# Moving the B/C row refill by two steps and changing an interleave ratio from 2:2 to 3:2 in a state-space plus ternary feed-forward layer

## The diff under test

The refill for state n+1 is emitted at channel step 0 of state n and no longer at step 2; the refill for the next chunk stays at step 226 (state 14, channel step 2). In the down projection the interleave takes three items of the main stream and two of the secondary per round, and no longer two and two.

```diff
@@ post_scan
                 if sc == 0 and i == 0:
                     yield lambda: emit_bc(0)
-                if q == 2 and n + 1 < 16:
+                if q == 0 and n + 1 < 16:
                     yield lambda n=n: emit_bc(g0 + n + 1)
                 if i == 226 and sc + 1 < NSC:
                     yield lambda: emit_bc(g0 + 16)
@@ down projection
     for g in range(NT // 2):
         sec = _chain(iter(f2_out(g - 1)) if g > 0 else iter(()),
                      iter(f2_a(g + 1)) if g + 1 < NT // 2 else iter(()))
-        _zipf(iter(f2_mm(g)), sec, 2, 2)
+        _zipf(iter(f2_mm(g)), sec, 3, 2)
```

## What the kernel has to compute

```python
xn = _layernorm(x)
x = x + mamba(xn) + ffn(xn)

# mamba, d_inner 2048, 16 states, chunks of 256 tokens, state reset per chunk
xc, res = split(xn @ W_in.T + b_in)
u = silu(causal_conv3(xc) + conv_b)
dlt, Bm, Cm = split(u @ W_x.T, [64, 80])
delta = softplus(dlt @ W_dt.T + b_dt)
dA  = exp(delta * A)                 # per channel and state
dBu = delta * Bm * u
h_t = dA_t * h_{t-1} + dBu_t
y   = sum_over_states(h_t * Cm_t) * silu(res)
out = y @ W_out.T + b_out

# ffn, hidden 1024, inner 4096: activations rounded to 8 bits, weights to -1/0/1
gate = silu(bitlinear(xn, w_gate)); up = bitlinear(xn, w_up)
return bitlinear(gate * up, w_down)
```

## Where the time went without the edit

| what | value |
|---|---|
| median of the timed runs | 5156.73 us (5155.15 to 5158.3) |
| profiled execution, its own time | 5158.92 us |
| span of its slowest core (core 3) | 5157.4 us; the cores 5131.1 to 5157.4 us |
| VectorE busy | 3799.7 us (74%) |
| ScalarE busy | 1857.9 us (36%) |
| TensorE matmul busy | 1596.0 us (31%) |
| DMA | 378.41 MB, mean 73 GB/s |
| granted TensorE clock, mean of core 3 | 0.663 |

### Its profile

One profiled execution on the slowest core, in us unless ns is written; L12 is line 12 of the kernel. 1 busy time (PEld: TensorE's weight loads), 2 busy tenths in 40 slices (PEclk: granted clock), 3 DMA queues, 4 the chain that ended last, 5 costly groups with the idle time before them and its releaser, 6 DMA issues.

```text
span 5157.4 us, 47083 instructions; the slowest of 8 cores (5131.1 to 5157.4 us)
## 1 busy us (share of the span) xinstructions
PE 1596.0 (31%) x7308; PEld 807.6 (16%) x7308; DVE 3799.7 (74%) x10735; ACT 1857.9 (36%) x4106; POOL 150.9 (3%) x252
## 2 busy tenths in 40 slices
PE   0134110500331041114113211411100178886766
PEld 0122000300120020002002100200000023333332
DVE  3426888888888888888888888888888666763231
ACT  1335434343443534434332432433232122324342
POOL 0100000000000000000000000000000000000000
PEclk9996555755665575556556555655555689998998
DMA  7542002400410240023002100300100243321666
GB/s 242 171 117 70 0 13 78 127 0 29 135 54 0 90 127 1 16 95 98 0 0 87 32 0 13 106 1 0 49 0 0 78 130 110 120 87 42 210 210 195
DMA packets 311056, 378.41 MB, mean 73 GB/s; under 512 B 15522, under 2 KB 253218, under 8 KB 308644
## 3 DMA queue, kind: packets, MB, share of 16 engines
q1 hardware_dynamic: 282532, 266.34, 17.3%
q0 software_dynamic: 26496, 96.48, 5.5%
q10 hardware_dynamic: 1728, 12.58, 0.8%
HBM read 329.22 MB, written 46.14 MB: 73 GB/s over the span
## 4 chain that ended last, share of the span: by engine, by line
DVE 39%; issue 20%; PE 16%; DMA 12%; ACT 11%; DVEq 1%; ACTq 0%; SPq 0%; POOL 0%; POOLq 0%
DVE hbuf L677 12%; DVE dbub L670 6%; DVE ypb L699 4%; ACT dAb L661 4%; DVE ypb L695 3%; DMA wdqt<-s_wdq 3%; PE psBC L640 2%; PE psG L940 2%; DVE yA L702 2%; PE psU L940 2%; PE psBC L647 2%; DVE pa L691 2%; DMA wo_buf<-s_woutT 2%; DMA s_xnfm<-trev 1%; PE psP L1120 1%
## 5 line engine op out<-in xcount | busy, mean ns | idle before, releaser
L677 DVE TENSOR_TENSOR_SCAN hbuf<-dAb,dbub 128x256 bf16<-128x256 bf16 x2048 | 1398.6, 683 | 187.9 <-ACT dAb L661 187.7
L661 ACT ACTIVATE dAb<-delta_t,alneg 128x256 bf16<-128x256 bf16 x2048 | 906.2, 500 | 74.7 <-DVE hbuf L677 65.1
L640 PE MATMUL psBC<-shstB,ones 1*128 1x256 f32 x256 | 146.7, 672 | 2020.4 <-DVE shstB L637 2020.4
L651 ACT ACTIVATE Bsb<-psBC 128x256 bf16<-128x256 f32 x128 | 49.1, 384 | 1892.7 <-PE psBC L647 1860.8
L670 DVE TENSOR_TENSOR dbub<-du_t,Bsb 128x256 bf16<-128x256 bf16 x2048 | 579.4, 283 | 6.0 <-ACT Bsb L651 2.4
L702 DVE TENSOR_TENSOR yA<-yA,ypb 128x256 f32<-128x256 f32 x1024 | 435.3, 425 | 109.5 <-DVE ypb L699 4.5
L640 PEld LDWEIGHTS psBC<-shstB,ones 1*128 1x128 f32 x256 | 61.2, 295 | 2074.9 <-issue 2074.9
L699 DVE TENSOR_TENSOR ypb<-ypb,pa 128x256 bf16<-128x256 bf16 x896 | 261.8, 292 | 95.6 <-DVE ypb L695 3.2
L510 PE MATMUL psI<-xnsc,wch 128*128 128x256 bf16 x2048 | 303.8, 311 | 70.3 <-DMA wch<-s_winT 53.7
L695 DVE TENSOR_TENSOR ypb<-hbuf,Csb 128x256 bf16<-128x256 bf16 x1024 | 272.3, 266 | 0.0
L752 PE MATMUL psOut<-wo_buf,gated 128*128 128x512 bf16 x256 | 116.7, 456 | 500.7 <-DVE gated L724 432.1
(11 more groups left out here) (156 smaller groups left out, 3363.7 us busy)
## 6 DMA issues: line engine op xcount, KB each, us to landing
wch<-s_winT SPq DMA_DIRECT2D x128, 512.0 KB, 5.1
wdqt<-s_wdq SPq DMA_DIRECT2D x64, 1024.0 KB, 6.9
wo_buf<-s_woutT SPq DMA_DIRECT2D x64, 512.0 KB, 4.8
wab<-wgT POOLq DMA_DIRECT2D x32, 512.0 KB, 3.7
wab<-wuT POOLq DMA_DIRECT2D x32, 512.0 KB, 3.7
wab<-wdT POOLq DMA_DIRECT2D x32, 512.0 KB, 3.6
wqf<-wgT SPq DMA_DIRECT2D x64, 256.0 KB, 3.2
wqf<-wuT SPq DMA_DIRECT2D x64, 256.0 KB, 3.0
```

Source lines behind the costliest of these rows:

```text
L640: P.op("tensor", lambda t, bk=bk: t.matmul(psBC[bk][:, 0:CH], ones2[64:65, 0:128], shstB[64:65, :], start=True, stop=True), reads=["shB", ...
L661: P.op("scalar", lambda s, q=q, n=n, b=b: s.activation(dAb[b][:], delta_t[p][:, q * CH:(q + 1) * CH], AF.Exp, bias=0.0, scale=alneg[:, q * ...
L677: P.op("vector", lambda v, b=b, b3=b3: v.tensor_tensor_scan(hbuf[b3][:], dAb[b][:], dbub[b3][:], 0.0, ALU.mult, ALU.add), reads=["dA:%d" % ...
```

## On the chip

Run time stayed within half a per cent, down by 0.24%.

The changed kernel took 5146.42 us (median of 15 runs, 5135.54 to 5152.63), the kernel before 5157.42 us beside it (14 runs). The ratio is 0.9976, 95% interval 0.9968 to 0.9984: about 12 us less, between 8 and 17 us. The profiled execution had a span of 5144.9 us on its slowest core (core 7); all cores lay between 5103.5 and 5144.9 us.

A forecast was written before the change was run, and what follows sets the result against it. VectorE was taken to pace the scan stage, and 1 MB weight loads to hold up the down projection. From 5156.7 us, plus 0 for the scan, minus 7 for the last stage, gave about 5150 us, range 5130 to 5170.

The forecast's parts named there:

- the sign: Whole kernel: slightly faster, about 5150 us from 5156.7 us; chance of within 2% 0.98.
- Gain of 1 us in each of seven groups: Down projection: three items between secondary ones put more matmul work beside each transpose eviction, gaining 7 us in all.
- The transposes that stand bare at a group's end: Down projection: the longer secondary stream leaves its last two transpose groups bare, about 1.5 us of TensorE idle each.
- the strongest contrary case: Scan: 0.7 us more at half the refills, 45 us; last stage: bare transposes, 21 us; about 5220 us, no chance given.
- At most 28 us to be won in the last stage: Down projection: groups with transposes take about 48 us, the last some 44; at most 4 us in each of seven.
- Zero for the refill's move: Scan stage: shuffle, matmul and copy move together, ScalarE's lead is still lost once per state; 0, give or take 10 us.
- 1.3 us at each of 128 refills: Scan stage: VectorE's waits for an exponential, 187.7 us in 141 waits, put at about 1.3 us per refill.
- The extra 1 us at the start of a chunk, eight times: Scan stage: a refill at a chunk's start lacks a scan and product before the first needed exponential; eight times about 1 us.

The follow-up runs named there:

- the sums placed late: Kernel before, two to two, with the stored part's load, two sums and previous group's store behind the next group's quantizing and transposing: 5176.64 us, ratio 1.0038.

## Afterwards

### Why the prediction was right in the sum and partly wrong in its reasons

The forecast was 5150 us, in 5130 to 5170 us; the measured 5146.42 us lies in it, and the sign is right. The main cause of the gain is the last stage, in which TensorE waits less for ScalarE to copy transposes out of the single PSUM buffer, because three matmuls and no longer two lie beside each copy. These waits fell from 58.3 to 48.0 us, the stage from 419.7 to 409.7 us; with the ratio changed alone it was 407.4 us, with the refill moved alone 418.7 us. With a second PSUM buffer for the transposes, at the old ratio, the waits fell to 3.1 us and the stage to 392.8 us; with that buffer the new ratio left the stage at 391.6 us.

**Gain of 1 us in each of seven groups.** The forecast let more matmul work lie beside each copy and counted 7 us for it, without a working. Right in mechanism, and small: 10 to 12 us by the medians of the stage, 9 to 18 us over the kernels profiled; the timed effect of the ratio alone, 0 to 12 us, holds 7 us as well. Rounded to tenths, the waits for a copy on core 3 show two changes. Of 46 waits before, 25 were of 1.0 to 1.2 us; of 42 after, 23 were of 0.8 to 0.9 us and one of 1.1 us. The matmul that the new ratio adds beside a copy takes 0.22 us off a wait, 23 times that is 5 us, and four waits fewer, at the mean of 58.4 / 46 = 1.3 us, are another 5 us. This is a rough split; why four fewer were seen was not isolated.

**The transposes that stand bare at a group's end.** They were forecast as a cost, up to 3 us a group in the strongest contrary case, 21 us in seven groups. They are there in six groups: two waits of about 1.3 and 1.5 us in each. But at the old ratio a group's last two transposes had waited 1.05 us each already, so the loss is about 0.7 us a group, 4 us in six, and it is contained in the 48.0 us: the gain of the others outweighs it. The contrary case counted the whole waits as new, and one group too many.

**At most 28 us to be won in the last stage.** The bound took 44 us for the last group, which has no transposes, and 48 us for one that has them. With the waits for copies gone the stage became 27 us shorter and then stood on the weight loads, for which TensorE waited 87.7 us in place of 63.0 us. The idea is borne out, the closeness of 27 and 28 us is luck: the 48 us stands in no row of the forecast, and on core 3 of the kernel before the seven groups ahead of the last one took (5096.2 - 4749.2) / 7 = 49.6 us each, which would have made the bound some 39 us.

**Zero for the refill's move.** The sum was right, but by luck, since effects cancelled that the forecast did not have: with that move alone the ratio was 0.9998 (0.9983 to 1.0012). The reason given, that shuffle, matmul and copy move together and the waits stay, was wrong. VectorE's waits for an exponential rose from 187.7 to 233.8 us on core 3 with that move alone. (The forecast's 1.3 us at each of 128 refills is the mean of the 141 waits; for each refill it is 1.5 us.) The contrary case in the forecast had named the mechanism: the products of the step before the scan that waits hide less after the refill of an even state. Two refills in the timeline of VectorE, kernel before; first one in an odd state, with one product ahead of the wait, then one in an even state.

```profile
1993.62 0.27 DVE L691 TENSOR_TENSOR pa<-hbuf,Csb 128x256 bf16<-128x256 bf16 x1
1993.80 0.28 DVE L670 TENSOR_TENSOR dbub<-du_t,Bsb 128x256 bf16<-128x256 bf16 x1
1995.93 0.69 DVE L677 TENSOR_TENSOR_SCAN hbuf<-dAb,dbub 128x256 bf16<-128x256 bf16 x1 [1.85 <-ACT dAb L661]
...
2012.81 0.26 DVE L695 TENSOR_TENSOR ypb<-hbuf,Csb 128x256 bf16<-128x256 bf16 x1
2013.17 0.29 DVE L699 TENSOR_TENSOR ypb<-ypb,pa 128x256 bf16<-128x256 bf16 x1
2013.57 0.42 DVE L702 TENSOR_TENSOR yA<-yA,ypb 128x256 f32<-128x256 f32 x1
...
2015.11 0.69 DVE L677 TENSOR_TENSOR_SCAN hbuf<-dAb,dbub 128x256 bf16<-128x256 bf16 x1 [0.91 <-ACT dAb L661]
```

The first scan waits 1.85 us, the second 0.91 us. At channel step 0 the product ahead of the wait belongs to the state before, so odd and even change places. Summed over the chunks on core 3, from the kernel before to the one with both changes, the waits behind the refills emitted in states 2, 4, ... 14 went from 59.7 to 122.8 us, and behind those in states 1, 3, ... 13 from 108.2 to 74.4 us. The contrary case counted 0.7 us more at half of the refills, 45 us. The measured rise, 46 us with the move alone, came near it by luck: by the sums above one half lost 63 us, 1.1 us a refill, and the other half, left out of the count, gained 34 us. The contrary case also missed that the rise did not reach the time. With the refill moved alone the waits for the out projection on the same core fell from 65.5 to 27.4 us, for the softplus from 30.8 to 16.9 us, and the shuffle's wait for a matmul of 8.2 us all but vanished.

The fall for the out projection has its reason in TensorE's queue. Before, the refill's matmuls stood behind the first out projection matmuls and held up the rest until VectorE came to its shuffles, as one wait of the kernel before shows (timeline of TensorE, core 3).

```profile
896.79 0.63 PE L752 MATMUL psO<-wo_buf,gated 128*128 128x512 bf16 x1
902.91 1.19 PE L640 MATMUL psBC<-shstB,ones 1*128 1x256 f32 x2 [5.49 <-DVE shstB L637]
903.89 1.06 PE L647 MATMUL psBC<-shstC,ones 1*128 1x256 f32 x2
904.88 0.61 PE L752 MATMUL psOut<-wo_buf,gated 128*128 128x512 bf16 x1
```

With the refill at step 0 its matmuls go first: at the same place of the kernel after they start at 893.89 us, the first out projection matmul at 895.87 us, and no wait for a shuffle lies between its matmuls. The likely reason for the cancelling, read from the queues and not shown by itself, is that ScalarE computes exponentials ahead while VectorE waits for the out projection, so that time taken from that wait is asked for at a later scan. With the refill moved in states 0 and 1 alone, the one wait fell by 29 us, the other rose by 30 us, and the ratio was 1.0009 (0.9993 to 1.0024). For the states behind them, the cancelling is read from the waits and was not isolated by a run.

**The extra 1 us at the start of a chunk, eight times.** The waits behind the refills emitted in state 0 rose from 13.8 to 21.4 us on core 3, 7.6 us, as forecast; they are part of the exchange above.

The Trainium skill, TensorE: Matmul & The Clock Gate, section "HAM oscillation — how this bites in real kernels", tells of a matmul kernel in which PSUM double-buffering "gave no further gain". That is one result of another kernel and no rule for this one: here the second buffer took 27 us off the last stage, in which TensorE had waited 58.3 us for copies out of the single buffer, beside 63.0 us for loads. The Trainium skill, PSUM — Partial Sum Buffer, section "Summary: rules for kernel authors", asks for a different bank when PSUM is read while a matmul runs. It gives no time for this, and no trace here shows in which bank a tensor lies; what the trace shows is that with the transposes in two tensors in turn the waits fell to 3.1 us.

### What to carry to other kernels

If a changed interleave ratio wins a little, look at which wait it shortens and try to take that wait away: here three to two won 10 to 12 us, a second PSUM buffer 27 us of the same stage, and both together no more than the buffer alone. In a stage bounded by one engine, count the waits of that engine in all lines before and after; a fall of 29 us in one line was worth nothing here, where another line rose by 30 us. When an edit is to isolate a load by moving it, check what the buffers behind it wait for afterwards, or the run measures the new wait.

### What the runs showed that was not expected

Moving a refill of two one-row matmuls by two steps redistributed some 100 us of VectorE's waits on core 3 (40 to 46 us up in one line, 52 to 59 us down in three) and left the median scan stage 4 to 5 us shorter, less than the cores of one kernel differ. On core 3 itself it was 12 us shorter, the balance of those waits; whether a few microseconds of it are real stays open, since the timed ratio of that move alone (0.9983 to 1.0012) holds both. The 72.2 us that ScalarE waited for seven stores, up to 15.8 us each, with the sums placed late, came with a last stage only 11 us longer. In the kernel before, the scan stage took about 3621 us on four cores, 3637 us on three and 3629 us on one. The waits of VectorE for the out projection inside the stage go with this: 24 to 27 us on the four, 44 to 46 us on the three, 34 us on the one, while those for an exponential were 186 to 192 us everywhere. Why a core falls into one group or the other is left open.
